# Two reorderings in the attention loop of a transformer block: GpSimd's halves of group 1 ahead of its dispatch, and VectorE's level-1 exponents of group 2 between residual and normalisation

## The chip, the cores and the metric

The kernel runs on one core of a Trainium2 chip. The metric is the device time of one execution in microseconds (us). Five engines work side by side and meet through semaphores: TensorE (PE, matmul, with PEld for its weight loads), VectorE (DVE), ScalarE (ACT), GpSimd (POOL) and SyncE (SP, which starts DMAs). Each engine runs its own instructions in the order in which they are written.

## The reference, cut to what matters

One transformer block on x of 8 batches x 512 tokens x 256 features, float32. A modulation computed from `c` gives six rows per batch. The attention has 16 heads of 64 and is hierarchical: exact within blocks of 16 tokens, and on averaged queries and keys at five coarser levels. A mixture of 8 experts with top 2 follows.

```python
h = _layernorm(x) * (1 + ca) + sa
qkv = h @ w_qkv.T;  q = q * DIM_HEAD ** -0.5
for _ in range(num_levels):                 # pairs of positions
    q = q.reshape(..., -1, 2, 64).mean(2);  k = likewise;  v = v.reshape(..., -1, 2, 64).sum(2)
...
S = S - S.max(-1, keepdims=True);  A = jnp.exp(S)      # per block of 16, at each level
y = A @ v;  Av = A.sum(-1)                             # added up over the levels
out = Ysum / (Asum + EPS)[..., None]
x = x + ga * (out @ w_out.T + b_out)
h = _layernorm(x) * (1 + cb) + sb
scores = softmax(h @ router_w);  w, idx = top_k(scores, 2)
x = x + gb * (sum_k w_k * expert_k(h) + bias)
```

## The kernel before

The kernel has an attention part, a loop over batches, and behind it an expert part over 72 tiles of 128 dispatched rows. Only the first is touched.

**Stages of the loop.** `over_batches` runs `body(b)` for b = 0 to 9 on every engine. Iteration b does the attention of batch b (`head(b)`, b up to 7), the second half of batch b - 1 (`tail(b)`, b = 1 to 8: division by the sums, output projection, residual, second layer norm) and the last of batch b - 2 (`late(b)`: routing, positions, dispatch of the rows to the experts' buffers in DRAM). Batch b has four groups g of four heads, and each engine goes through g = 0 to 3.

**Group work.** PE makes queries and keys (L892, four jobs of 128x512 in `pA`), ACT evacuates them (L674) to `qT`, `kT`; PE makes the values (L909), and the level-0 scores in `pS` (`scores`, L914). POOL adds neighbouring positions of `qT` and `kT` down to the coarse levels: `pool_qk(b, g)`, 14 instructions of L498 and L503. PE makes scores from these (`pooled_scores`, also L914). "Level 1" in the code of DVE and ACT means all those coarse levels together. DVE forms the exponents (`exponents`: scale and mask L1219, maximum L1226, subtraction L1229, twice, for e = 0 and 1; 256 columns at level 0 and 128 at level 1), ACT takes the exponential (L694), DVE sums (L1239) and transposes (`weights`, L1246 to L1257), and PE multiplies by the values (`products`, L976).

**Tail work.** In group 1 DVE turns the sums of the batch before into reciprocals (`sums`: L1262 to L1271), ACT copies the high half, and L1274 subtracts it to give the low half `den_l` (16x512). PE spreads the two over the heads (`broadcast_sums`, eight pairs L1002, L1003, in two PSUM banks), and DVE multiplies (`divide`, L1282, eight times). ACT and DVE (L1286) split the results, and PE projects them in group 2 (L1012), in two halves. DVE's `residual` forms x2 and its statistics (L1296 to L1179), POOL's `rstd` (L486, L488) takes the power -1/2, and DVE's `normalise2` (L1309) waits for it. POOL's `modulate2` (L554, L557) follows, and PE transposes the result in group 3 (L1021). POOL's `residual` (L549, 128x1024, a sum `xr` + bias row) is a preparation for DVE's L1300. `dispatch(b - 2)` is eight indirect DMAs from POOL (L568), by the slots that DVE writes in group 0 (L1393). `pool_h(b + 1)` halves the next batch's input, which DVE splits into high and low parts (`split_inputs`, L1402).

**What orders the work.** All orders are written out by hand, as calls in `body`. POOL's in an iteration from 2 to 7: pool_qk 0, dispatch, residual, pool_qk 1, rstd of the next batch's first norm, pool_qk 2, rstd of the second norm, modulate2, pool_qk 3, pool_h. PE's in each group: queries and keys, a piece of the tail or late work, a third of the values, scores, the rest of the values, products of the group before, more tail work, pooled scores. The waits that matter:

```python
def pool_qk(b, g):      pool.wait_ge(s_pe, job(b, g, 3) + 1);  pool.wait_ge(s_sc[1], 2 * step)
def dispatch(b):        pool.wait_ge(s_sl, needed);  pool.wait_ge(s_h2, b + 1)
def scores(b, g):       pe.wait_ge(s_mk[1], 4 * step)      # level-1 masks (L1219) of the group before
def pooled_scores:      pe.wait_ge(s_mk[0], 2 * step + 2);  pe.wait_ge(s_qk, 12 * step + 12)
def broadcast_sums(b):  pe.wait_ge(s_dl, b + 1)            # L1274
def normalise2(b):      dve.wait_ge(s_rs2, b + 1);  dve.wait_ge(s_disp, 16 * TOPK * TT * b)
```

Of the kernel before, what the change touches and what calls it, by code (L numbers as in the profile page):

```python
# [66 lines left out]
def some(count):  # L67

    return not (isinstance(count, int) and count <= 0)
# [23 lines left out]
def job(b, g, i):  # L93
    return b * JOBS + (KD + 7 * g + i)


def build(nc, x, cT, wmod, wqkv, wout, b_out, router, w13, w2, ffn_bias, consts, sel, out):
# [6 lines left out]
    with ctx:  # L104
# [237 lines left out]
        def head(b):  # L342

            return not (isinstance(b, int) and b >= BATCH)

        def tail(b):

            return not (isinstance(b, int) and not 1 <= b <= BATCH)

        def late(b):  # L350

            return not (isinstance(b, int) and b < 2)

        def following(b):
            return not (isinstance(b, int) and b >= BATCH - 1)
# [122 lines left out]
        def _(pool):  # L478
# [18 lines left out]
            def halve(dst, src, s):  # L497
                nc.gpsimd.tensor_tensor(dst[:, :, :], src[:, :, 0::2], src[:, :, 1::2], ALU.add).then_inc(s, 1)  # L498

            def halve_part(dst, lo, n, src, block, s):  # L500

                pairs = src[:, :, 0:64 * n].rearrange("p k (n r s) -> p k n r s", r=32, s=2)[:, :, :, 16 * block:16 * block + 16, :]
                nc.gpsimd.tensor_tensor(dst[:, :, lo:lo + 16 * n].rearrange("p k (n r) -> p k n r", r=16),  # L503
                                        pairs[:, :, :, :, 0], pairs[:, :, :, :, 1], ALU.add).then_inc(s, 1)
# [18 lines left out]
            def pool_qk(b, g):  # L523
                step = b * GROUPS + g
                pool.wait_ge(s_pe, job(b, g, 3) + 1)
                if some(2 * step):
                    pool.wait_ge(s_sc[1], 2 * step)
                done = 12 * step
                halve(qP[0], qT, s_qk)
                halve(kP[0], kT, s_qk)  # L530
                halve_part(qC, 0, 8, qT, 1, s_qk)
                pool.wait_ge(s_qk, done + 2)
                halve(qP[1], qP[0], s_qk)
                halve(kP[1], kP[0], s_qk)
                halve_part(qC, P, 4, qP[0], 1, s_qk)
                pool.wait_ge(s_qk, done + 5)
                halve(qP[2], qP[1], s_qk)
                halve(kP[2], kP[1], s_qk)
                halve_part(qC, P + 64, 2, qP[1], 1, s_qk)
                pool.wait_ge(s_qk, done + 8)  # L540
                halve(kP[3], kP[2], s_qk)
                halve_part(qC, P + 96, 1, qP[2], 1, s_qk)
                halve_part(qC, P + 112, 1, qP[2], 1, s_qk)

            def residual(b):

                pool.wait_ge(s_xres, 16 * (b + 1))
                pool.wait_ge(s_rows, 16 * (b + 1))
                nc.gpsimd.tensor_tensor(xr[:, :, :], xr[:, :, :],  # L549
                                        rows[:, 1:2, :].broadcast_to([P, TT, D]), ALU.add).then_inc(s_xrb, 1)  # L550
# [35 lines left out]
            def body(b):  # L586
                if head(b):
                    if not tail(b):
                        pool_h(0)
                    pool_qk(b, 0)  # L590
                if late(b):
                    dispatch(b - 2)
                if tail(b):
                    residual(b - 1)
                if head(b):
                    pool_qk(b, 1)
                    if following(b):
                        rstd(b + 1, mv1, rstd1, s_mv1, s_ve1, s_rs1)
                    pool_qk(b, 2)
                elif tail(b):  # L600


                    pool.wait_ge(s_y, 2 * BATCH * GROUPS)
                    pool.wait_ge(s_qk, 12 * BATCH * GROUPS)
                    pool.wait_ge(s_xrb, BATCH)
                    nc.gpsimd.memset(w2_raw[FTAIL:P, 5 * D:6 * D], 0.0).then_inc(s_pad, 1)
                    pool.wait_ge(s_pad, 1)
                if tail(b):
                    rstd(b - 1, mv2, rstd2, s_mv2, s_ve2, s_rs2)
                    if head(b):  # L610
                        modulate2(b - 1)
                if head(b):
                    pool_qk(b, 3)
                    if following(b):
                        pool_h(b + 1)
# [553 lines left out]
        def _(dve):  # L1169
# [119 lines left out]
            def residual(b):  # L1289

                dve.wait_ge(s_xrb, b + 1)
                if some(16 * b):
                    dve.wait_ge(s_x2st, 16 * b)
                for half in range(2):
                    dve.wait_ge(s_op, 2 * b + half + 1)
                    v.tensor_tensor(x2[:, 2 * half:2 * half + 2, :],  # L1296
                                    pM[:, half, :].rearrange("p (t n) -> p t n", n=D),
                                    rows[:, 0:1, :].broadcast_to([P, 2, D]), ALU.mult).then_inc(s_xg, 1)
                dve.wait_ge(s_xg, 2 * b + 2)
                v.tensor_tensor(x2[:, :, :], x2[:, :, :], xr[:, :, :], ALU.add).then_inc(s_x2, 1)  # L1300
                dve.wait_ge(s_x2, b + 1)
                stats(b, x2, bn2, mv2, s_bn2, s_mv2)

            def normalise2(b):
                dve.wait_ge(s_rs2, b + 1)
                if some(16 * TOPK * TT * b):
                    dve.wait_ge(s_disp, 16 * TOPK * TT * b)
                for t in range(TT):
                    last = v.tensor_scalar(h2[:, t, :], x2[:, t, :], mv2[:, t, 0:1], rstd2[:, t:t + 1],  # L1309
                                           ALU.subtract, ALU.mult)  # L1310
                last.then_inc(s_xn2, 1)
# [130 lines left out]
            def body(b):  # L1442
                if tail(b):
                    keep_sums(b - 1)
                if isinstance(b, int) and b == 0:
                    split_pooled(b)
                if late(b):
                    choose(b - 2)
                for g in range(GROUPS):
                    if g == 1 and tail(b):  # L1450
                        sums(b - 1)
                    if g == 2 and tail(b):
                        low_results(b - 1, 1)
                        if not head(b):
                            first_expert_low()
                    if head(b):
                        exponents(b, g, 0)
                    if g == 1 and tail(b):
                        divide(b - 1)
                    if g == 3 and following(b):  # L1460
                        split_inputs(b + 1)
                    if head(b):
                        weights(b, g, 0)
                    if g == 1 and tail(b):
                        low_results(b - 1, 0)
                    if g == 3 and tail(b):
                        keep_residual(b - 1)
                    if g == 0 and isinstance(b, int) and b == 0:
                        for group in range(2, GROUPS):
                            low_wqkv(group)  # L1470
                    if g == 2 and isinstance(b, int) and b == 0:
                        for part in (den_h, den_l):
                            for half in range(2):
                                last = v.tensor_copy(part[:, half * D:(half + 1) * D], zrow[:, :])
                            last.then_inc(s_wol, 1)
                        dve.wait_ge(s_woh, 2)
                        v.tensor_tensor(wout_l, wout_sb[:, :, :], f32(wout_h), ALU.subtract).then_inc(s_wol, 1)
                    if g == 0 and late(b):
                        slots(b - 2)
                    if g == 1 and following(b):  # L1480
                        stats1(b + 1)
                    if g == 2:
                        if following(b):
                            normalise1(b + 1)
                        if tail(b):
                            residual(b - 1)
                            normalise2(b - 1)
                            if not head(b):
                                modulate_last(b - 1)
                    if head(b):  # L1490
                        exponents(b, g, 1)
                        if g == GROUPS - 1 and following(b):
                            split_pooled(b + 1)
                        weights(b, g, 1)
# [194 lines left out]
```

## Time and profile before

| | |
|---|---|
| three runs | 1443.08, 1445.80, 1445.95 us (median 1445.8) |
| profiled execution | 1442.4 us, span 1440.6 us, mean granted clock of PE 0.924 |
| PE busy | 1214.2 us (84%) |
| DVE busy | 945.1 us (66%) |
| POOL busy | 582.0 us (40%) |
| ACT busy | 429.6 us (30%) |
| loop iterations 1 to 7 | from about 95 to 783 us, some 98 us each |
| in this stretch of 688 us | PE busy 599.5, DVE 601.3, POOL 318.8, ACT 235.4 us |

Busy times say where an engine is loaded, not where it delays another. For that the timelines are read side by side: a row of a timeline gives the start from the span's begin in us, the duration in us, the engine, the line, the operation, what it writes and reads, and how many instructions are merged in the row; in square brackets, how long the engine idled before it and who released it. A duration that is long for its shape is an instruction that was held up after it was issued.

### The profile page before, as it was taken

What the parts mean: (1) busy time and instruction counts of PE and PEld (TensorE: products, weight loads), DVE (VectorE), ACT (ScalarE), POOL (GpSimd) and SP (SyncE); (2) the same over time, 40 slices, a digit from 0 to 9 for tenths busy, and PEclk for the clock granted to TensorE, in tenths of its full rate; (3) what the DMA queues carried; (4) which work ended last, traced back from release to release, by engine and by line L of the source; (5) the groups of instructions that cost most, each with busy time, mean ns of one, the idle gap of its engine ahead of it and who ended that gap; (6) DMA issues with size and microseconds to landing.
All of it is one profiled execution on the core that took longest, in us unless ns stands there. A gap on an engine that the chain in (4) does not pass through costs nothing.

```text
span 1440.6 us, 39287 instructions
## 1 busy us (share of the span) xinstructions
PE 1214.2 (84%) x14456; PEld 1108.5 (77%) x14457; DVE 945.1 (66%) x2400; ACT 429.6 (30%) x733; POOL 582.0 (40%) x694
## 2 busy tenths in 40 slices
PE   5988997979879979989796527999999999999930
PEld 4876886868768868868685427999999999999930
DVE  5998888998888888989878553333333333333336
ACT  3453433423423424333232212222222222222200
POOL 4452544552543455445513231050422513506645
PEclk9999998989989989989898758999999999999965
DMA  5310030030300300301201231121221221214338
GB/s 181 104 50 2 2 123 5 30 97 2 96 30 1 97 30 2 126 2 41 72 2 45 93 133 34 38 96 40 98 99 36 96 96 36 100 37 120 102 96 258
DMA packets 70206, 99.11 MB, mean 69 GB/s; under 512 B 6544, under 2 KB 62496, under 8 KB 68816
## 3 DMA queue, kind: packets, MB, share of 16 engines
q1 hardware_dynamic: 51472, 58.25, 12.6%
q0 software_dynamic: 8256, 29.76, 6.0%
q10 hardware_dynamic: 10368, 9.44, 1.9%
q8 instruction: 92, 1.51, 0.4%
q14 instruction: 18, 0.15, 0.0%
HBM read 60.55 MB, written 36.88 MB: 68 GB/s over the span
## 4 chain that ended last, share of the span: by engine, by line
PE 59%; DVE 27%; issue 7%; POOL 3%; ACT 2%; DMA 1%; DVEq 0%; POOLq 0%; SPq 0%; ACTq 0%
PE pM L1126 11%; PE pA L1113 10%; PE pS L1113 10%; PE pA L909 5%; DVE AT L1246 5%; PE pM L1012 4%; PE pY L976 4%; PE pA L892 4%; PE pY L1137 3%; PE pS L914 2%; DVE den L1271 2%; PE pM L1002 2%; DVE sm L1219 2%; DVE AT L1249 2%; DVE sm L1229 2%
## 5 line engine op out<-in xcount | busy, mean ns | idle before, releaser
L1582 DVE TENSOR_TENSOR YT<-pS,YT 128x704 f32<-128x704 f32 x72 | 64.2, 891 | 199.8 <-ACT YT L834 199.8
L674 ACT ACTIVATE work<-pA 128x512 f32<-128x512 f32 x224 | 131.4, 594 | 206.6 <-PE pA L892 149.8
L892 PE MATMUL pA<-hT_h,big 128*128 128x512 f32 x512 | 170.6, 404 | 5.8 <-ACT work L674 4.0
L1126 PE MATMUL pM<-big,hT_h 128*128 x864 | 160.3, 286 | 6.0 <-issue 4.0
L1113 PE MATMUL pA<-big,hC_h 128*128 x576 | 146.4, 336 | 1.1 <-DVE hC_l L1569 1.1
L1126 PEld LDWEIGHTS pM<-big,hT_h 128*128 128x128 f32 x864 | 134.9, 189 | 11.5 <-issue 9.5
L1113 PE MATMUL pS<-big,hC_h 128*128 x576 | 139.8, 325 | 0.0
L1246 DVE STREAM_TRANSPOSE AT<-sm 32x256 f32<-32x256 f32 x256 | 111.2, 434 | 29.3 <-PE pY L976 23.2
L1126 PE MATMUL pM<-big,hT_l 128*128 x432 | 121.6, 281 | 0.0
L892 PEld LDWEIGHTS pA<-hT_h,big 128*128 128x128 f32 x512 | 96.7, 189 | 31.0 <-ACT work L674 4.8
L1574 DVE TENSOR_TENSOR hT_l<-pY,hT_h 128x768 fp32r<-128x768 f32 x72 | 68.9, 958 | 75.5 <-ACT hT_h L677 75.5
L834 ACT ACTIVATE YT<-pA 128x704 f32<-128x704 f32 x72 | 54.7, 760 | 212.8 <-PE pS L1113 212.8
L568 POOL DMA_INDIRECT dispatched_rows<-h,slot x64 | 62.7, 980 | 132.6 <-DVE slot L1393 115.5
L1012 PE MATMUL pM<-big,YN_h 128*128 128x256 f32 x512 | 98.1, 294 | 15.9 <-DVE YN_l L1286 15.9
L677 ACT ACTIVATE hT_h<-pY 128x768 fp32r<-128x768 f32 x72 | 58.6, 814 | 156.8 <-PE pY L1137 156.8
L909 PE MATMUL pA<-big,hT_h 128*128 128x256 f32 x512 | 100.9, 295 | 0.9 <-issue 0.9
L892 PE MATMUL pA<-hT_l,big 128*128 128x512 f32 x256 | 101.7, 397 | 0.0
L1113 PEld LDWEIGHTS pS<-big,hC_h 128*128 128x128 f32 x576 | 101.3, 189 | 0.0
L486 POOL TENSOR_SCALAR rstd<-mv 128x4 f32<-128x4 f32 x16 | 3.7, 229 | 240.7 <-DVE mv L1179 240.7
L694 ACT ACTIVATE sm<-sm 128x128 f32<-128x128 f32 (+1 forms) x128 | 45.1, 363 | 183.9 <-DVE sm L1229 183.6
L1113 PEld LDWEIGHTS pA<-big,hC_h 128*128 128x128 f32 x576 | 98.2, 191 | 1.5 <-issue 1.5
L1012 PEld LDWEIGHTS pM<-big,YN_h 128*128 128x128 f32 x512 | 82.5, 198 | 20.8 <-DVE YN_l L1286 19.6
(213 smaller groups left out, 3066.4 us busy)
## 6 DMA issues: line engine op xcount, KB each, us to landing
expert_rows<-zrow SPq DMA_DIRECT2D x8, 1152.0 KB, 6.7
YT<-dispatched_rows SPq DMA_DIRECT2D x72, 128.0 KB, 2.1
expert_rows<-YT ACTq DMA_DIRECT2D x72, 128.0 KB, 1.7
work<-w POOLq DMA_DIRECT2D x6, 1408.0 KB, 7.3
x_sb<-x SPq DMA_DIRECT2D x8, 512.0 KB, 7.4
xr<-x SPq DMA_DIRECT2D x8, 512.0 KB, 7.6
rows<-mod_rows SPq DMA_DIRECT2D x8, 512.0 KB, 8.8
x_after_attention<-x SPq DMA_DIRECT2D x8, 512.0 KB, 3.1
```

The lines of the kernel that those rows point to most:

```text
L568: nc.gpsimd.indirect_dma_start(xs_dram, bass.IndirectOffsetOnAxis(ap=slot[:, k, t:t + 1], axis=0), h2[:, t, :], None).then_inc(s_disp, 16)
L674: nc.scalar.activation(dst, src, ACT.Copy).then_inc(s_pe, 1)
L677: nc.scalar.activation(dst, src, ACT.Copy).then_inc(s, 1)
L892: last = mm(pA[:, (KD + 7 * g + i) % 2, :], still, moving, start=(k == 0 and m == 0), stop=(k == KD - 1 and m == 2))
L909: last = mm(pA[:, (KD + 7 * g + 4 + i) % 2, (u % 2) * 4 * DH:(u % 2 + 1) * 4 * DH], still, moving, start=(k == 0 and m == 0), stop=(k == K ...
L976: last = mm(dst, val, src, start=(u == 0), stop=(u == UNITS - 1), skip_group_check=True)
L1012: last = mm(pM[:, half, t * D:(t + 1) * D], still, moving, start=(c == 0 and m == 0), stop=(c == 7 and m == 2))
L1113: last = mm(p13[half // 2][:, half % 2, 0:FF // 2], still, moving, start=(k == 0 and m == 0), stop=(k == KD - 1 and m == 2))
L1126: last = mm(pXY[:, 1, 0:D], still, moving, start=(c == 0 and m == 0), stop=(c == FC - 1 and m == 2))
L1246: v.transpose(AT[q, e, 0:2 * TT, quad * 32:(quad + 1) * 32], flat[:, 0:2 * TT, :]).then_inc(s_at, 1)
L1574: v.tensor_tensor(hid_l, pH[:, :, 0:3 * P].rearrange("p a (c n) -> p a c n", c=3), f32(hid_h), ALU.subtract).then_inc(s_hT, 1)
L1582: v.tensor_tensor(hh[:, :, :], p13[1][:, :, 0:FF // 2], gg[:, :, :], ALU.mult).then_inc(s_mu, 1)
```

## The change

Two edits. On POOL `pool_qk(b, 1)` is called ahead of `dispatch(b - 2)` and POOL's `residual(b - 1)` instead of behind them. On DVE, in group 2 of iterations 1 to 7, `exponents(b, 2, 1)` is called between DVE's `residual(b - 1)` and `normalise2(b - 1)` instead of behind `normalise2`. No instruction is added, removed or altered.

```diff
@@ GpSimd, body(b)
                     pool_qk(b, 0)
+                if head(b):
+                    pool_qk(b, 1)
                 if late(b):
                     dispatch(b - 2)
                 if tail(b):
                     residual(b - 1)
                 if head(b):
-                    pool_qk(b, 1)
                     if following(b):
                         rstd(b + 1, mv1, rstd1, s_mv1, s_ve1, s_rs1)
                     pool_qk(b, 2)
@@ VectorE, body(b), group 2
                         if tail(b):
                             residual(b - 1)
+                            if head(b):
+                                exponents(b, g, 1)
                             normalise2(b - 1)
                             if not head(b):
                                 modulate_last(b - 1)
                     if head(b):
-                        exponents(b, g, 1)
+                        if g != 2 or not tail(b):
+                            exponents(b, g, 1)
                         if g == GROUPS - 1 and following(b):
                             split_pooled(b + 1)
                         weights(b, g, 1)
```

## Rows read from the trace of the kernel before

**Rows 1.** The page, the chain that ended last, by engine
```profile
PE 59%; DVE 27%; issue 7%; POOL 3%; ACT 2%; DMA 1%; DVEq 0%; POOLq 0%; SPq 0%; ACTq 0%
```

**Rows 2.** Timeline of PE, b = 2, start of the sums' broadcast
```profile
221.11 0.77 PE L1002 MATMUL pM<-big,sel_p 128*128 128x512 f32 x1 [5.27 <-issue]
```

**Rows 3.** Timeline of DVE, L1274 in b = 1, 2, 7 and 8
```profile
122.48 0.68 DVE L1274 TENSOR_TENSOR big<-den,big 16x512 fp32r<-16x512 f32 x1 [0.76 <-ACT big L677]
...
216.53 4.49 DVE L1274 TENSOR_TENSOR big<-den,big 16x512 fp32r<-16x512 f32 x1 [0.77 <-ACT big L677]
...
713.03 4.12 DVE L1274 TENSOR_TENSOR big<-den,big 16x512 fp32r<-16x512 f32 x1 [0.76 <-ACT big L677]
...
796.42 0.68 DVE L1274 TENSOR_TENSOR big<-den,big 16x512 fp32r<-16x512 f32 x1 [0.77 <-ACT big L677]
```

**Rows 4.** Timeline of POOL, beside L1274 in b = 2 and b = 8
```profile
216.12 2.36 POOL L549 TENSOR_TENSOR xr<-xr,rows 128x1024 f32<-128x1024 f32 x1
...
220.41 1.07 POOL L503 TENSOR_TENSOR qC<-work 128x256 f32<-128x256 f32 x1
...
796.17 0.96 POOL L568 DMA_INDIRECT dispatched_rows<-h,slot  x1 [0.30 <-issue]
```

**Rows 5.** Timeline of PE, level-0 scores of group 3, b = 1 and 7
```profile
169.65 1.31 PE L914 MATMUL pS<-work 64*32 64x32 f32 x128 [1.87 <-DVE sm L1219]
...
764.03 1.16 PE L914 MATMUL pS<-work 64*32 64x32 f32 x112 [1.83 <-DVE sm L1219]
```

**Rows 6.** Timeline of PE, pooled scores of group 1, b = 1, 2 and 7
```profile
131.95 0.76 PE L914 MATMUL pS<-kP,qC 64*32 64x32 f32 x64
...
230.65 0.76 PE L914 MATMUL pS<-kP,qC 64*32 64x32 f32 x64
...
726.50 0.76 PE L914 MATMUL pS<-kP,qC 64*32 64x32 f32 x64
```

**Rows 7.** Timeline of ACT, fourth evacuation of group 1, b = 2
```profile
205.63 0.60 ACT L674 ACTIVATE work<-pA 128x512 f32<-128x512 f32 x1 [0.81 <-PE pA L892]
```

**Rows 8.** One line, L1282: ns min/median/max, then first and last start
```profile
L1282 DVE TENSOR_TENSOR YT<-pM,YT x64: 673/690/693, 125.6 to 804.2; 128x512 f32<-128x512 f32 x64
```

**Rows 9.** Timeline of DVE, level-1 exponents of groups 0 and 1, b = 2
```profile
205.08 0.41 DVE L1219 SCALAR_TENSOR_TENSOR sm<-pS,cst 128x64 f32<-128x64 f32 x2
...
206.81 0.29 DVE L1229 TENSOR_TENSOR sm<-sm,mx 128x128 f32<-128x128 f32 x1
...
240.30 0.29 DVE L1229 TENSOR_TENSOR sm<-sm,mx 128x128 f32<-128x128 f32 x1
...
241.27 1.07 DVE L1229 TENSOR_TENSOR sm<-sm,mx 128x128 f32<-128x128 f32 x1
```

**Rows 10.** Timeline of POOL, group 1; ends of pool_qk(b, 3), b = 1, 2, 7
```profile
176.96 0.43 POOL L503 TENSOR_TENSOR qC<-qP 128x32 f32<-128x32 f32 x2
...
240.12 1.05 POOL L488 TENSOR_TENSOR rstd<-rstd,halfneg 128x4 f32<-128x4 f32 x1
241.15 1.04 POOL L498 TENSOR_TENSOR qP<-work 128x512 f32<-128x512 f32 x1
...
275.60 0.44 POOL L503 TENSOR_TENSOR qC<-qP 128x32 f32<-128x32 f32 x2
...
771.35 0.44 POOL L503 TENSOR_TENSOR qC<-qP 128x32 f32<-128x32 f32 x2
```

**Rows 11.** Timeline of DVE, statistics and normalise2, b = 2
```profile
261.84 0.37 DVE L1179 BATCH_NORM_AGGREGATE mv<-bn 128x2 f32<-128x6 f32 x4
263.85 1.38 DVE L1309 TENSOR_SCALAR h<-x,mv,rstd 128x256 f32<-128x256 f32 x4 [1.64 <-POOL rstd L488]
```

**Rows 12.** Timeline of PE, pooled scores of group 3, b = 1, 2, 7
```profile
180.14 0.76 PE L914 MATMUL pS<-kP,qC 64*32 64x32 f32 x64
...
277.89 0.76 PE L914 MATMUL pS<-kP,qC 64*32 64x32 f32 x64
...
773.38 0.76 PE L914 MATMUL pS<-kP,qC 64*32 64x32 f32 x64
```

## Prediction

> **What bounds the kernel now.** I read the page first: the chain that ended last lies 59% on TensorE (PE) and 27% on VectorE (DVE) [rows 1], so a microsecond is worth something where one of the two waits for the other. GpSimd (POOL) is hardly on the chain, but it can hold VectorE up. The loop over batches ends with b = 7 at about 783 us; the expert stage behind it is not touched. So I laid the timelines of PE, DVE, POOL and ACT of iteration b = 2 side by side, and then those of the other iterations; they repeat.
>
> Two stalls of PE matter in every iteration. The first is in group 1: PE idles 5.27 us ahead of the broadcast of the sums (L1002), which needs the low half of the reciprocals, DVE's L1274 [rows 2]. L1274 works on 16x512 and takes 0.68 us in b = 1, but 4.49 us in b = 2 and 4.12 us in b = 7; the four between look the same [rows 3]. In b = 2 it is issued at 216.53 us, while POOL has begun the residual sum L549 at 216.12; POOL goes straight on into the halves of group 1 and L1274 ends at 221.02, inside POOL's third instruction after L549 (L503, from 220.41) [rows 3, 4]. In b = 1 there is no dispatch, POOL is idle there, and there is no delay. The second stall is in group 2: PE waits 1.83 to 2.0 us ahead of the level-0 scores of group 3 (L914), in all seven iterations 1 to 7, of which the first and the last stand in [rows 5]. It waits for the mask instructions (L1219) of the level-1 exponents of group 2, which DVE begins only behind normalise2.
>
> **Part A, POOL's order in group 1.** Nothing is added or removed. The 14 instructions of pool_qk(b, 1) move ahead of the 8 indirect DMAs of the dispatch and the residual sum. In b = 1 only the residual moves; the dispatch exists in b = 2 to 7, six times.
>
> Gain. From the start of L1274 to the end of the sums' broadcast (the pooled scores, L914, start next on PE) b = 1 takes 131.95 - 122.48 = 9.47 us; b = 2 takes 230.65 - 216.53 = 14.12 and b = 7 takes 726.50 - 713.03 = 13.47 [rows 3, 6]. The six have a mean of 13.52, so 4.05 us each, 24.3 us in all, if after the change DVE meets a POOL that doesn't disturb it, as in b = 1. The difference is more than L1274's own 3.4 to 3.8, since the following exponents also become free. What POOL then does is the dispatch: the halves can start when ACT has evacuated the fourth job of group 1, at 205.63 + 0.60 = 206.23 us [rows 7], take some 6.5 us, and the eight DMAs follow from about 213 to 223 us. That covers L1274 at 216.5. Does a dispatch disturb it? In b = 8 L1274 starts at 796.42, inside an indirect DMA of 796.17 to 797.13, and takes 0.68 us [rows 3, 4]. The residual sum then falls on the divisions L1282; they read PSUM and one SBUF tensor, and all 64 of them take 673 to 693 ns, though POOL computes beside some [rows 8].
>
> Cost. The halves now meet the level-1 exponents of group 0. The second L1229 starts at 206.81 (0.29 us) [rows 9], when POOL's first instruction, of 1.05 us, has run for some 0.5 us. The nearest row is L1229 at 241.27, which met the same instruction (qP, POOL from 241.15) and took 1.07 us, 0.78 more [rows 9, 10]. Lowest: it gets in when that instruction ends, 0.5 us lost. Highest: it fares as L1274 and gets in only after the third, 2.2 us lost. This is on the path (exponents, sums, reciprocals, PE), so it counts six times: 3 to 13 us. I take 0.6 each, 3.6 us, by the nearest row. The transposes, reduces and the sums from PSUM that follow have no second SBUF input, and L1282's constancy says that these pass.
>
> The Trainium skill (SBUF — State Buffer, "Who interferes with whom") states that a VectorE instruction with two SBUF inputs contends with a GpSimd instruction that reads SBUF, through an exclusive lock held for the full instruction. That two-input instructions are the ones hit, the trace agrees (0.68 against 4.49 us); by "one instruction" alone the cost here would be 3 us, while L1274 waited through more than one.
>
> What is moved past: the dispatch comes about 7 us later. Its slots were ready at 206, its rows are next overwritten by normalise2 at 263.85 [rows 11], some 40 us after the new end. The residual sum ends at about 225.5, and DVE reads it at about 259. The POOL task behind it, the reciprocal roots for the next batch, starts at 240. All of that is cover enough. The wait of pool_qk(b, 1) for ACT now stands ahead of the dispatch, and costs 0.3 us there, for nothing. Part A: 24.3 - 3.6 = 20.7 us.
>
> **Part B, DVE's order in group 2.** Now DVE ends the statistics at 262.21, idles 1.64 us for the reciprocal roots from POOL, and starts normalise2 at 263.85 [rows 11]. The exponents put in between take, undisturbed, from 205.08 to 207.10, 2.02 us [rows 9]. Their pooled scores are on PSUM since 259. So they fill the 1.64 us, and normalise2 comes 0.38 us later. Do they collide with POOL's power instruction? The first L1229 at 240.30 ran its 0.29 us inside such an instruction (240.12 to 241.17) [rows 9, 10]: no.
>
> Gain. PE's wait ahead of the scores of group 3 goes: the masks are through at about 263.6, and PE arrives at 266.3. Seven waits add up to 13.6 us, the first 1.87 and the last 1.83 [rows 5]. Behind it DVE has more slack: the same exponents stood beside POOL's two modulations, and the weights and transposes come about 4 us earlier, so DVE isn't late for PE's products.
>
> Cost. What is late next is POOL. It does modulate2, pool_qk(b, 3) and, for the next batch, pool_h, in that order behind normalise2. PE needs pool_qk(b, 3) for its pooled scores, and these now come up to 2 us sooner. Slack today: b = 1 180.14 - 177.39 = 2.75, b = 2 277.89 - 276.04 = 1.85, b = 7 773.38 - 771.79 = 1.59 us [rows 10, 12]; b = 5 is like b = 2, and b = 3, 4, 6 are about 3. POOL comes later by the 0.38 and by what DVE's two-input instructions, the split of the next batch's input above all (2 x 0.68 us), take from it, since they now fall into its halves: 0 to 1.5 us, I take 0.5. With 0.9 us together, b = 2 and 5 wait 0.9 + 1.97 - 1.85 = 1.0 each, b = 7 1.1, the others nothing: 3.1 us. With 0.3 it would be 1.4, with 1.9 some 9.2. Part B: 13.6 - 3.1 = 10.5, between 4.4 and 12.2 us.
>
> **Sum.** 20.7 + 10.5 = 31.2 us. The profiled execution took 1442.4 us, 3.4 under the median of the three runs, 1445.8; that gives 1411.2 on its scale and 1414.6 us against the median. Both gains stay, since PE has work without a gap from each stall to the next and the last iteration hands over to a serial tail (b = 8, 9).
>
> **Rivals.**
> *POOL eats part B.* Its chain behind normalise2 has up to 2 us less room. If DVE's instructions lengthen it by over 1.5 us, PE only swaps the wait for the scores for one for the pooled scores: A alone with B between 0 and 4, about 1423 us. For it: slacks of 1.6 to 1.9 us in three iterations. Against: about 3 in the others. 0.20.
> *The dispatch holds DVE as arithmetic does.* It now lies under L1274 and two L1229: up to 0.96 us each, three times six, 17.3 us less gain, 1432 us. By the Trainium skill's section named above a GpSimd instruction that reads SBUF blocks such an instruction, and the dispatch reads its slots there. The row of b = 8 speaks against it. 0.05.
> *Slower: the burst of halves shuts DVE out to its end.* Then the second L1229 of group 0 waits until 213, about 6 us on the path, 36 in all, and in group 3 the exponents are held as well, which leaves B some 4: 36 - 24.3 - 4 = 8 us slower, 1454 us. It decides from a mean wait of 4.7 us an iteration. Against: no two-input instruction waited beyond POOL's third. 0.04.
> *Nothing to measure.* PE's stalls close but reopen elsewhere in the same iteration (its instruction supply stops it now and then): 1446 us. 0.03.
>
> **How the numbers follow.** My forecast has 0.68. Its own range is A 11 to 21.3 and B 4.4 to 12.2 us, 1412 to 1430, and with 3 us for the scatter of the runs 1407 to 1431. That takes in the first rival and leaves out the slower one, the null and part of the third. A change of under 0.2% (2.9 us) can't be told from none. Faster 0.92, same 0.04, slower 0.04.
>
> **What would show it.** L1274 at 0.7 us in b = 2 to 7, and PE's idle time ahead of L1002 near 2 us instead of 5.3; the second L1229 of group 0 at about 0.9 us; the indirect DMAs behind the halves and still 0.96 us each. DVE no longer idle ahead of normalise2, PE with no wait ahead of the scores of group 3, and a wait of about 1 us ahead of the pooled scores of group 3 in b = 2, 5 and 7. The prediction is wrong if L1229 in group 0 takes over 2.5 us, or if the new wait for POOL is over 1.5 us in most iterations.

## The result, and the profile after

The changed kernel takes 1404.05 us (median of four, 1398.81 to 1410.65) against 1444.78 us before; the ratio is 0.9721, with a 95% interval of 0.9676 to 0.9766. It was measured twice more, with five runs each: 0.971 (0.969 to 0.973) and 0.9722 (0.9702 to 0.9742). So the gain is some 40 us where 31 were forecast, and 1404 lies just below the range of 1407 to 1431.

The profiled execution took 1406.08 us, with a span of 1404.3 us, 36.3 less than before. It lies 2 us above the median, and the profiled execution before lay 2 to 3 us below its own, so that the traces show 36 of the 40 us. In the code after, lines from the first edit to the second carry a number one higher: L1275 is the old L1274, L1003 the old L1002. Two counts of the kernel's description and of the prediction are off: `pool_qk` is 12 instructions in the code and in the trace, not 14, and there are four coarser levels, not five. No step of the argument hangs on them.

The chain that ended last, by engine, in the changed kernel ([rows 1] before): VectorE has lost five points and GpSimd has gained four.

```profile
PE 62%; DVE 22%; POOL 7%; issue 6%; ACT 1%; DMA 1%; POOLq 0%; DVEq 0%; SPq 0%; ACTq 0%
```

**Part A.** One line of the changed kernel, L1275 (ns min/median/max): the low half of the reciprocals now takes 0.68 us in all eight iterations, against up to 4.49 in [rows 3].

```profile
L1275 DVE TENSOR_TENSOR big<-den,big x8: 679/680/680, 121.8 to 759.5; 16x512 fp32r<-16x512 f32 x8
```

DVE's timeline in b = 2, group 0 and then group 1 ([rows 3, 9] before):

```profile
205.17 0.77 DVE L1230 TENSOR_TENSOR sm<-sm,mx 128x128 f32<-128x128 f32 x1
...
215.38 0.68 DVE L1275 TENSOR_TENSOR big<-den,big 16x512 fp32r<-16x512 f32 x1 [0.76 <-ACT big L678]
```

POOL's timeline beside it: the halves, then the dispatch, then the residual sum.

```profile
204.76 1.04 POOL L498 TENSOR_TENSOR qP<-work 128x512 f32<-128x512 f32 x1 [11.56 <-ACT work L675]
...
211.89 1.23 POOL L568 DMA_INDIRECT dispatched_rows<-h,slot  x1 [1.36 <-issue]
...
221.97 2.40 POOL L549 TENSOR_TENSOR xr<-xr,rows 128x1024 f32<-128x1024 f32 x1
```

The second subtraction of group 0 meets the first halves and takes 0.77 us instead of 0.29: that is the price. L1275 runs inside the dispatch undisturbed: that is the gain.

PE's timeline in b = 2, broadcast and pooled scores of group 1 ([rows 2, 6] before):

```profile
216.16 0.48 PE L1003 MATMUL pM<-big,sel_p 128*128 128x512 f32 x1 [1.66 <-issue]
...
224.37 0.76 PE L915 MATMUL pS<-kP,qC 64*32 64x32 f32 x64
```

The wait ahead of the broadcast is 1.66 us, not 5.27, and from L1275 to the pooled scores it is 8.99 us, not 14.12. The profile names no releaser ("issue") for this wait; by the code, `broadcast_sums` stands there for the low half, and the matmul follows its end.

**Part B.** DVE's timeline in b = 2 ([rows 11] before): the exponents fill the idle time, and none of their instructions is held up. From the end of the statistics to normalise2 it is 1.83 us where 1.64 were idle.

```profile
255.68 0.37 DVE L1180 BATCH_NORM_AGGREGATE mv<-bn 128x2 f32<-128x6 f32 x4
255.97 0.38 DVE L1220 SCALAR_TENSOR_TENSOR sm<-pS,cst 128x64 f32<-128x64 f32 x2
...
256.70 0.29 DVE L1230 TENSOR_TENSOR sm<-sm,mx 128x128 f32<-128x128 f32 x1
...
257.68 0.29 DVE L1230 TENSOR_TENSOR sm<-sm,mx 128x128 f32<-128x128 f32 x1
257.88 1.38 DVE L1310 TENSOR_SCALAR h<-x,mv,rstd 128x256 f32<-128x256 f32 x4
```

PE's timeline in b = 2, scores and pooled scores of group 3 ([rows 5, 12] before): the wait ahead of the scores is gone, and one of 1.78 us for GpSimd stands ahead of the pooled scores.

```profile
260.09 1.32 PE L915 MATMUL pS<-work 64*32 64x32 f32 x128
...
271.36 0.93 PE L915 MATMUL pS<-kP,qC 64*32 64x32 f32 x64 [1.78 <-POOL qC L503]
```

What PE waited for between the first and the last low half, 122.48 to 796.42 us before (the line waited with, the releaser, us in total, times, longest):

```profile
PE pM L1002 <- issue: 33.7, 7, 5.9
PE pS L914 <- DVE sm L1219: 14.0, 9, 2.0
...
PE pY L976 <- DVE MG L1257: 7.7, 2, 6.6
PE pA L909 <- issue: 6.5, 3, 3.5
...
PE pA L892 <- ACT work L674: 2.0, 2, 1.1
```

and in the changed kernel, 121.81 to 759.50 us:

```profile
PE pM L1003 <- issue: 18.0, 7, 3.1
PE pS L915 <- POOL qC L503: 12.7, 7, 2.2
...
PE pA L910 <- issue: 4.2, 3, 1.9
PE pY L977 <- DVE MG L1258: 3.2, 1, 3.2
```

The third part of the story is in these two fences: the waits for DVE's transposes (7.7 to 3.2), for ACT's evacuations (2.0 to 0) and the stops of PE's instruction supply (6.5 to 4.2 in this line) also shrank, and PE's busy time in the stretch fell from 580.2 to 573.1 us with the same 8982 matmul instructions. A stop of supply is here an idle time of PE inside a group of matmuls for which the profile shows no releaser; all such stops together, over three lines, make 8.9 us before and 5.5 after (4.5 and 7.0 in two further profiles of the changed kernel). What they have to do with the fetching of instructions is told under the zero fill.

**Segments.** To compare kernels I cut each iteration at four starts on the timelines: the low half (the old L1274), the pooled scores of group 1, the scores of group 3, the pooled scores of group 3, and the next low half. The table has the sums of b = 1 to 7 in us, each from one profile; the three of the changed kernel show that segment IV scatters by 3.4 us and the others by 1.1 or less. The runs in it are told below.

| kernel | I: low half to pooled 1 | II: to scores 3 | III: to pooled 3 | IV: to next low half | all |
|---|---|---|---|---|---|
| before | 90.6 | 263.6 | 71.6 | 248.1 | 673.9 |
| changed | 66.3 | 249.6 | 77.9 | 243.9 | 637.7 |
| part A alone | 66.3 | 263.5 | 72.1 | 248.1 | 650.0 |
| part B alone | 90.1 | 249.5 | 78.2 | 238.9 | 656.6 |
| changed, again | 65.2 | 249.4 | 78.2 | 240.5 | 633.2 |
| changed, third | 65.5 | 249.4 | 78.0 | 241.6 | 634.4 |
| before, modulation cut | 90.7 | 257.3 | 66.8 | 242.4 | 657.2 |
| changed, modulation cut | 66.8 | 249.4 | 65.0 | 245.4 | 626.6 |
| halves 3 before modulation | 66.4 | 249.4 | 79.3 | 253.6 | 648.8 |
| the same, PE turned round | 66.3 | 249.4 | 57.8 | 278.2 | 651.6 |
| fill moved | 65.0 | 251.8 | 78.1 | 240.1 | 634.9 |
| before, residual sum last | 77.1 | 263.8 | 68.3 | 250.8 | 660.0 |

### The profile page after: what moved, and what is told of

Its sections match the earlier page's. It is cut to its first block, busy times and chain, and to the rows that moved or that the text cites. A ratio compares the mean times of both kernels' runs of the same rounds, so it can differ in the third digit from the quotient of the medians.

```text
span 1404.3 us, 39287 instructions
## 1 busy us (share of the span) xinstructions
PE 1207.7 (86%) x14456; PEld 1103.8 (79%) x14457; DVE 906.5 (65%) x2400; ACT 427.9 (30%) x733; POOL 587.1 (42%) x694
## 4 chain that ended last, share of the span: by engine, by line
PE 62%; DVE 22%; POOL 7%; issue 6%; ACT 1%; DMA 1%; POOLq 0%; DVEq 0%; SPq 0%; ACTq 0%
PE pM L1127 11%; PE pA L1114 10%; PE pS L1114 10%; PE pA L910 6%; PE pA L893 5%; DVE AT L1247 5%; PE pM L1013 5%; PE pY L977 4%; PE pY L1138 3%; PE pS L915 2%; DVE den L1272 2%; PE pM L1003 2%; DVE YN_l L1287 1%; POOL kP L498 1%; PE pM L1004 1%
## 5 line engine op out<-in xcount | busy, mean ns | idle before, releaser
L893 PE MATMUL pA<-hT_h,big 128*128 128x512 f32 x512 | 173.7, 410 | 3.4 <-ACT work L675 1.6
L1013 PEld LDWEIGHTS pM<-big,YN_h 128*128 128x128 f32 x512 | 81.9, 196 | 20.7 <-DVE YN_l L1287 19.5
L321 POOL DMA_DIRECT2D work<-w x6 | 3.4, 563 | 224.9 <-PE pM L1127 224.9
L498 POOL TENSOR_TENSOR qP<-work 128x512 f32<-128x512 f32 x32 | 33.6, 1049 | 145.0 <-ACT work L675 145.0
```

What stands on the lines that cost most here:

```text
L893: last = mm(pA[:, (KD + 7 * g + i) % 2, :], still, moving, start=(k == 0 and m == 0), stop=(k == KD - 1 and m == 2))
L1013: last = mm(pM[:, half, t * D:(t + 1) * D], still, moving, start=(c == 0 and m == 0), stop=(c == 7 and m == 2))
```

## The experiments

### Each part alone, and the changed kernel again

Part A alone:

```diff
                     pool_qk(b, 0)
+                if head(b):
+                    pool_qk(b, 1)
                 if late(b):
                     dispatch(b - 2)
                 if tail(b):
                     residual(b - 1)
                 if head(b):
-                    pool_qk(b, 1)
```

> Part A alone: the halves of group 1 ahead of the dispatch, VectorE's order as before. Theory S (the gains are those of two separate sets of waits, as read from the two traces: 24.3 us from L1274 to the end of the broadcast, less 0.5 us in each of six second L1229): 1444.8 - 21.4 = 1423.4 us, the 2.0 us waits of PE ahead of the scores of group 3 all still there. Rival C (the 7 us that the forecast lacked come with any shortening of PE's idle time, through its instruction supply and its clock): 1415 to 1419 us, with fewer or shorter stalls of PE's supply than the 8.9 us of before.

Measured: 1418.68 us against 1443.79, ratio 0.9819 (0.9797 to 0.9841), 25 us. Segment I falls by 24.3 us, as read before the change; the others stand. The waits of 2 us ahead of the scores of group 3 are all there, and the stops of supply are 8.9 us as before. So the mechanism of rival C is wrong for part A, though the time lies in its range of 1415 to 1419. Theory S fell short by a few us: the second L1229 of group 0 was 2.7 us longer in all, and segment IV, in which it lies, is as long as before. By iteration segment IV is up to 1.6 us shorter (b = 6) and up to 1.2 us longer (b = 7) than before, so stops of supply and the clock hide the term. What made up for it isn't settled.

Part B alone:

```diff
                         if tail(b):
                             residual(b - 1)
+                            if head(b):
+                                exponents(b, g, 1)
                             normalise2(b - 1)
...
                     if head(b):
-                        exponents(b, g, 1)
+                        if g != 2 or not tail(b):
+                            exponents(b, g, 1)
```

> Part B alone: the level-1 exponents of group 2 ahead of normalise2, GpSimd's order as before. The prediction's step: 13.6 - 3.1 = 10.5 us, 1434.3 us. Theory S (from the trace of both: 14.1 us less up to the scores of group 3, 6.3 us more up to the pooled scores, since PE there waits 1.7 us for GpSimd in every iteration): 7.8 us, 1437 us. Rival C (closing that 2 us wait also spares PE the slow stretch of clock that follows it, worth 1.4 us in the four iterations that had it, and shortens stalls of supply): 12 to 15 us, 1430 to 1433 us, and the values' matmuls behind the scores of group 3 last 3 us instead of 4.5 in every iteration.

Measured: 1427.62 us, ratio 0.9901 (0.9874 to 0.9927), 16 us, a little beyond rival C and twice theory S. Segment II falls by 14.1 us, III rises by 6.5, and IV falls by 9.3, which no term of the prediction held. Of the two effects of rival C, the first is the clock. The windows of the kernel before (stretch; us, then the busy us of PE, PEld, DVE, ACT and POOL with counts; granted clock, DMA share, GB/s), over the values' matmuls behind the 2 us wait in b = 3 and in b = 2:

```profile
366.70:371.20 4.50, 4.50 (x33) 4.49 (x26) 4.25 (x20) 1.39 (x3) 4.50 (x7) 0.62 0.01 4
269.50:272.70 3.20, 3.20 (x35) 3.04 (x26) 3.05 (x14) 1.40 (x3) 3.20 (x5) 1.00 0.02 5
```

and the same matmuls of the changed kernel in b = 3:

```profile
354.30:357.30 3.00, 3.00 (x32) 3.00 (x26) 2.78 (x13) 0.60 (x1) 2.92 (x3) 1.00 0.02 5
```

A granted clock of 1.00 is the level of 2.4 GHz; 0.62 is a mean over a stretch spent mostly at 1.2. Before, the clock fell after the wait of 2 us in three of the seven iterations (3, 4 and 6), in which segment III is 1.1 to 1.3 us longer than in b = 2; without the wait it stays up there. (In A alone, with the same waits, it was b = 1, 2, 4 and 6.) In b = 1 segment III is 0.9 us longer too, but at full clock: there it is a stop of supply, which no kernel with part B shows.

```profile
172.90 0.28 PE L909 MATMUL pA<-big,hT_h 128*128 128x256 f32 x1 [0.93 <-issue]
```

In B alone neither gained time at this place: PE stands 1.75 to 2.15 us for GpSimd ahead of the pooled scores in every iteration, and what it saves earlier it waits for there. So the range of rival C came nearly true by luck; most of the gain it didn't foresee came in segment IV, from DVE. The other effect, the stops of supply, is below, under the modulation and the fill.

The new wait for GpSimd has a price in clock of its own. In the changed kernel the queries and keys behind it ran at low clock in b = 1, 2, 4 and 6, and took 7.1 to 7.4 us there and 5.9 in b = 3 and 5, some 5.6 us in all. The windows are of b = 2 and of b = 5:

```profile
272.20:279.40 7.20, 7.20 (x33) 5.78 (x27) 4.72 (x12) 2.32 (x5) 3.55 (x8) 0.80 0.55 183
552.20:558.10 5.90, 5.90 (x39) 4.77 (x27) 4.90 (x13) 2.43 (x4) 3.77 (x8) 1.00 0.41 136
```

In the two further profiles of the changed kernel it was two iterations and one, and in B alone none, with waits of the same length. What decides it isn't shown.

The changed kernel again:

> The changed kernel once more, in the same job. Its four runs spread from 1398.8 to 1410.7 us, so the gain is known only to about 6 us. Theory S: 1444.8 - 29.2 = 1415.6 us would be the sum of the two parts alone, and anything lower needs something that neither part gives alone. Rival C: 1404 us, as measured, and the sum of the gains of the two parts alone lies near 40 us.

Measured: 1402.05 us, ratio 0.971 (0.969 to 0.973), 42 us. The parts alone give 25 and 16, so they add up, and theory S, with 29 us, is short in both parts: 21.4 us against 25 in A, 7.8 against 16 in B.

### GpSimd's halves of group 3 ahead of the modulation

```diff
                     rstd(b - 1, mv2, rstd2, s_mv2, s_ve2, s_rs2)
-                    if head(b):
-                        modulate2(b - 1)
                 if head(b):
                     pool_qk(b, 3)
+                if tail(b) and head(b):
+                    modulate2(b - 1)
+                if head(b):
...
```

> The changed kernel with one more reordering on GpSimd: pool_qk(b, 3) ahead of modulate2(b - 1). If GpSimd's lateness is what took back part B (PE waits 1.7 to 2.2 us for it ahead of the pooled scores of group 3, seven times, 12.7 us), this wait goes and the time falls by 6 to 12 us below the changed kernel. Rival: the halves now sit where the modulation was, the modulation ends 6 us later and PE waits for it ahead of its transposes (L1021 on the old numbers): no gain, within 3 us of the changed kernel.

Measured: 1415.22 us, ratio 0.98 (0.9778 to 0.9822): 13 us slower than the changed kernel, worse than the rival said. PE's timeline in b = 1, 2 and 3 (L1023 is the old L1021, the transposes of h2):

```profile
177.23 1.09 PE L1023 MATMUL pM<-cst,h 128*128 128x128 f32 x8 [1.70 <-POOL h L557]
...
272.36 1.09 PE L1023 MATMUL pM<-cst,h 128*128 128x128 f32 x8 [1.76 <-POOL h L557]
...
365.50 1.09 PE L1023 MATMUL pM<-cst,h 128*128 128x128 f32 x8 [1.76 <-POOL h L557]
```

The wait kept its size and moved one step ahead. In segment IV a price came on top: the supply stops are back at 9.2 us, from 4.5 to 7.0, PE waits 0.3 us for DVE's split of the next input in five iterations, and 1.1 us for ACT in b = 5. The clock is not that price: the queries and keys ran low in b = 2, 4 and 6, at 0.80 in b = 2, and the changed kernel has the same there.

With PE's order turned round as well:

```diff
-                        if g == 3:
-                            transposed_h2(b - 1)
                     if head(b):
                         pooled_scores(b, g)
+                    if g == 3 and tail(b):
+                        transposed_h2(b - 1)
```

> The changed kernel with GpSimd's pool_qk(b, 3) ahead of modulate2(b - 1), as in the run that came out slower, and with TensorE's order in group 3 turned round to match: the pooled scores ahead of the transposes of h2. In that earlier run the wait for GpSimd only moved from the pooled scores to the transposes (1.6 to 1.8 us, 3.0 in b = 7) and TensorE's clock was low after it. By the traces the halves would now end near the time at which TensorE has finished the products, and the modulation 5 us after, against transposes that come 0.8 us after the products. Theory: each of TensorE's two steps still meets GpSimd's end, so the wait stays with the transposes, now 1 to 4 us: 1405 to 1415 us. Rival: the wait shrinks under 0.5 us, seven times 1.8 us less than the changed kernel, 1388 to 1394 us.

Measured: 1413.93 us, ratio 0.9805 (0.9785 to 0.9825), beside the changed kernel in the same job:

> The changed kernel a third time, as the yardstick of the run beside it: 1402 us within 3 us, with TensorE's wait of 1.7 to 1.9 us ahead of the pooled scores of group 3 in b = 1 to 6 and 2.1 in b = 7.

Measured: 1402.9 us, ratio 0.9722 (0.9702 to 0.9742), with waits of 1.77 to 1.78 us and 2.16 in b = 7. In the kernel turned round the pooled scores never wait, and the transposes wait 0.8 to 1.1 us (2.4 in b = 7), but the split of the next input comes late for the next step. Its waits of PE, 122 to 775 us:

```profile
PE pM L1023 <- POOL h L557: 8.4, 7, 2.4
...
PE pA L894 <- DVE hT_l L1404: 6.0, 6, 1.0
```

and the queries and keys that follow both, in b = 2, ran at a mean clock of 0.63:

```profile
274.55:283.00 8.45, 8.45 (x24) 6.69 (x25) 7.55 (x20) 2.31 (x4) 2.25 (x7) 0.63 0.25 83
```

They take 8.65 us from the first start to the last end, where they take 5.8 at full clock and 7.1 in b = 2 of the changed kernel. But b = 3 and 5 took 7.3 and 7.4 us, and b = 1, 4 and 6 kept the full clock. So two waits of 1 us close together cost more clock than one of 1.8 in this one iteration; in all it is 5.8 us here, and 5.6 and 1.6 in the first and the third profile of the changed kernel. More than there are also the waits, 14.4 us in all instead of 12.7, and the stops of supply, 9.6 us instead of 4.5 to 7.0. How the rest of the 11 us is made up isn't settled.

### The modulation cut down

`modulate2` works on 128x8 instead of 128x1024, in both of its instructions; that part of the computation is left out.

```diff
-                nc.gpsimd.tensor_tensor(h2[:, :, :], h2[:, :, :],
-                                        rows[:, 2:3, :].broadcast_to([P, TT, D]), ALU.mult).then_inc(s_hm, 1)
+                nc.gpsimd.tensor_tensor(h2[:, 0:1, 0:8], h2[:, 0:1, 0:8],
+                                        rows[:, 2:3, 0:8], ALU.mult).then_inc(s_hm, 1)
...
```

On the changed kernel:

> The changed kernel with GpSimd's two modulations cut from 128x1024 to 128x8 elements each (the routing then sees nearly unmodulated rows; this part is left out). It frees GpSimd 4.6 us ahead of pool_qk(b, 3). If the wait of 1.7 to 2.2 us ahead of the pooled scores is what B has left on the table: it is gone in all seven iterations, and the time falls by 12.7 us or a little more (the clock), to 1387 to 1391 us. If another wait (the evacuations, the split of the input) stands right behind it: under 6 us.

Measured: 1394.62 us against 1441.71, ratio 0.9665 (0.965 to 0.968), some 7 us below the changed kernel. Segment III falls by 13 us, as expected, so the wait for GpSimd is what had stood there. But IV is 1.5 to 5 us longer than in the three profiles of the changed kernel: the stop of supply in b = 3 is back at 3.49 us, and in b = 7 PE waits 7.1 us for DVE instead of 3.2. Nearly half of what the shorter GpSimd chain returns is lost again behind it: the low half starts when DVE comes to it, and a PE that is earlier waits elsewhere.

On the kernel before:

> The kernel before with the same two modulations cut to 128x8 (left out as well). The order is the old one, but the subtraction L1229 between the two mask instructions no longer meets GpSimd's modulation, which held it 1.6 us. Theory P (most of the 2 us wait of TensorE ahead of the scores of group 3 was that collision, not the order): the wait falls to about 0.4 us and the time by 20 us or more, more than part B gave. Rival O (the wait comes from the order: behind the 1.64 us idle and the 1.38 us normalise2): the wait stays above 1.5 us, and the gain stays under 12 us.

Measured: 1426.16 us, ratio 0.9886 (0.9867 to 0.9905), 16 us, between the theories. PE's timeline, scores of group 3, b = 1 and 2:

```profile
169.82 1.30 PE L914 MATMUL pS<-work 64*32 64x32 f32 x128 [1.00 <-DVE sm L1219]
267.24 1.30 PE L914 MATMUL pS<-work 64*32 64x32 f32 x128 [1.11 <-DVE sm L1219]
```

The wait is 1.0 to 1.1 us, from 2.0: about one half was the collision of the first L1229 with the modulation, the other half the order. And segment IV falls by 5.7 us with the old order. In it b = 2 takes 34.8 us and b = 5 34.9, against 36.7 and 37.2 before; with part B alone they take 34.8 and 34.9 too. These were the two iterations where PE stood 0.93 and 1.09 us for ACT. What the two kernels share is that DVE isn't held up by the modulation. So DVE's lateness after group 2 reached PE in b = 2 and 5, and part B removed it there.

### The zero fill moved

The changed kernel, with the fill behind the first half of the projection:

```diff
-                if head(b):
+                if head(b) and not tail(b):
                     sp.dma_start(ys_dram[bass.ds(b * FILL, FILL), :]...
...
+                    if head(b):
+                        sp.wait_ge(s_op, 2 * b - 1)
+                        sp.dma_start(ys_dram[bass.ds(b * FILL, FILL), :]...
```

> The changed kernel, with one DMA moved: the zero fill of 1152 KB at the start of each iteration (1 to 7) waits for the first half of the projection in group 2 instead. In the traces TensorE stops inside the values' matmuls of group 0 for as long as the burst of loads and stores at the start of an iteration lasts (before, b = 3: stopped 389.6 to 393.1 us, burst about 382 to 393; changed: stopped 377.5 to 379.1, burst 369 to 379). Theory D (TensorE's instructions are fetched behind that burst; part B gains some 4 us because the burst comes 1.7 us earlier against TensorE): with 3.3 us less in the burst the remaining supply stalls of group 0, 4.0 to 5.5 us in all, fall under 1.5 us, and the time by 4 to 8 us, to about 1396 to 1399 us. Rival (the stalls are a matter of place in the instruction stream, not of the burst): stalls as before, 1403 us within 2 us; or they turn up in group 2, where the fill now runs.

Measured: 1401.25 us, ratio 0.9724 (0.9703 to 0.9745), no different from the changed kernel. The stop in b = 3 is gone (3.49 us before, 1.64 in the changed kernel). It was inside one group of matmuls, and ended with the burst: windows of the kernel before, then of the changed one, over the stop, show the DMA engines 91% and 83% busy.

```profile
389.60:393.10 3.50, 0.01 (x2) 0.00 (x1) 3.19 (x10) 0.81 (x3) 0.00 (x0) 1.00 0.91 322
```

```profile
377.50:379.10 1.60, 0.00 (x0) 0.00 (x0) 1.47 (x6) 0.00 (x0) 0.00 (x0) 1.00 0.83 310
```

But a new stop of 1.81 us came in group 2 of b = 5, beside the moved fill, and those of b = 1 (1.30 us) and b = 6 (1.95) stayed; the last begins after the burst has ended. All stops together still take 5.7 us, where theory D wanted under 1.5, so D as it was stated is wrong. In one of three profiles of the changed kernel the stop of b = 3 was only 0.30 us as well, so a single absence is weak evidence; the new one in b = 5, seen in no other profile, is stronger.

The traces say more of the stops. The DMA queue q8, of kind "instruction", carries packets of 16 KB, 71 of them between the first and the last low half of the kernel before, at a median distance of 8.4 us. All 63 stops of the twelve profiles, from 0.16 to 3.51 us long, end 1.2 to 1.65 us behind the end of such a packet. For the stop of b = 3 in the kernel before, this is the queue in 390.3 to 391.5 us, 1.6 us before PE goes on:

```profile
q8 instruction: 1, 0.02, 5.6%
```

A spread of half a microsecond in 63 cases leaves little room for chance: PE most likely stops there for its next block of instructions. The trace doesn't say which engine a packet is for. The packet behind the stop of b = 6 began while the burst still ran or had just ended (654.30 us with the fill moved, with the DMA engines 93% busy in the 2 us ahead of it), so the burst may have delayed it too; but other stops, as those of b = 1 at 208 us, have no burst near. How long a packet had been asked for isn't in the trace.

### The residual sum last, in the old order

```diff
                 if late(b):
                     dispatch(b - 2)
+                if head(b):
+                    pool_qk(b, 1)
                 if tail(b):
                     residual(b - 1)
                 if head(b):
-                    pool_qk(b, 1)
```

> The kernel before with GpSimd's order in group 1 changed to dispatch, pool_qk(b, 1), residual. L1274 is then issued when GpSimd is in the first halves (128x512, 1.05 us each) instead of in the residual sum. If an instruction of VectorE gets in at the end of the GpSimd instruction in progress, L1274 takes up to 1.7 us; if it has to let pass as many as it did before (it got in behind the second after the one in progress), 2.5 to 3.2 us.

Measured, one run: 1428.03 us against 1441.71. L1275 (the old L1274) took 1.30 to 2.18 us in b = 2 to 7. DVE and POOL in b = 2:

```profile
216.94 2.18 DVE L1275 TENSOR_TENSOR big<-den,big 16x512 fp32r<-16x512 f32 x1 [0.76 <-ACT big L678]
```

```profile
216.52 1.05 POOL L498 TENSOR_TENSOR qP<-work 128x512 f32<-128x512 f32 x1
217.52 1.04 POOL L498 TENSOR_TENSOR kP<-work 128x512 f32<-128x512 f32 x1
```

It ended at 219.12, half a microsecond behind the end of kP, so it let the instruction in progress and one more pass. In four iterations it was issued inside qP, in two (b = 3 and 6, 1.30 us) inside kP; its end followed kP in all six. Neither expectation fits fully: it isn't always the end of the instruction in progress, and it is never the third. In the kernel before, too, L1274 came in behind kP and ahead of L503 in all six iterations. The shorter L1229 of group 0 (128x128), issued inside qP, did come in right behind qP. So it may be the kind of the two instructions that decides, and not the count; no run tries that. Segment I falls by 13.5 us: over half of part A's gain comes from keeping the residual sum off L1274.

## Why the prediction was wrong, and where it was right

The direction, and the two stalls that the edits remove, were right; the size was short by 9 us in the medians and 5 in the profiled executions. By the parts alone 4.4 us of it are in A (25.1 for 20.7, interval 23 to 29) and 5.7 in B (16.2 for 10.5, interval 10.5 to 18). By its own sign, a new wait for POOL of over 1.5 us in most iterations, the prediction was wrong. Its range has a slip besides: 1412 to 1430 with 3 us to either side is 1409 to 1433, not 1407 to 1431; the measured time lies below both.

*Part A, gain:* forecast 24.3 us, measured 24.3 in segment I, in the changed kernel and in A alone. Taking b = 1 as the picture of a quiet GpSimd was right.

*Part A, cost, a failed step:* forecast 0.6 us for the second L1229 in each of six iterations, 3.6 in all; it was 0.77 - 0.29 = 0.48 in b = 2, 2.9 in all, and no other instruction there was held. The dispatch didn't disturb L1275. But in A alone the term isn't found in the end time. Beside part B a trace of it is: segment IV of b = 5 takes 34.86 us with B alone, and 35.23 to 35.26 in four profiles with both parts. Where A alone made up for the delay of L1229 stays open.

*Part B, gain:* forecast 13.6 us, measured 14.1 in segment II. Normalise2 came 0.19 us later, not 0.38.

*Part B, GpSimd's lateness:* forecast waits of 1 us in three iterations, 3.1 in all; measured 1.7 to 2.2 in all seven, 12.7. Two things were misread. First, pool_qk(b, 3) takes 7.1 us (264.15 to 271.22 in b = 2) instead of 6.0; that is 1.1 of collisions, where 0.5 was taken. Second, the slack of about 3 us in b = 1, 3, 4 and 6 was not slack. In 3, 4 and 6 it held 1.1 to 1.3 us lost to PE's low clock behind the very wait that the change removes, and in b = 1 a stop of supply of 0.93 us. When the wait went, PE came about 3 us sooner, not 2. The net of both, segment III, is a loss of 6.3 us (6.5 in B alone). The first rival's wait thus came true in all iterations, but it didn't eat part B. The new wait was also priced without the low clock behind it, some 5.6 us in the first profile of the changed kernel and none in B alone.

*Part B, the failed step:* "Behind it DVE has more slack", priced at nothing. Segment IV gave 9.3 us in B alone, and 4.2, 7.6 and 6.5 in the three profiles of the changed kernel, which hold the delays of L1229 and the low clock as well. In B alone, read off the timelines: 1.9 and 2.4 us in b = 2 and 5, where PE had waited for ACT behind a late DVE; 2.5 us in b = 7, where PE waits for DVE's transposes with nothing left to cover it (6.65 us before, 3.28 with B alone); and 2.6 us in the other four, 1.6 of it the shorter stop of supply in b = 3. The cut modulation, in the old order, shows the pieces of b = 2 and 5 too, but not that of b = 7, where the wait stays at 7.05 us. So for b = 7 the cause within part B isn't tried separately. Part of the 9.3 us is likely the other side of segment III: what PE now waits for GpSimd it no longer waits for DVE and ACT. With both parts and the modulation cut, where the wait for GpSimd is gone, the one for DVE in b = 7 is back at 7.1 us. The two segments together fell by 2.7 us in B alone, where a loss of 3.1 was forecast. Two errors of opposite sign thus stand in the sum of part B, and its miss is smaller than that of the second alone by luck.

*Sum for part B:* 14.1 - 6.5 + 9.3 = 16.9 us, near the 16 measured, against 10.5.

*Rivals:* that the dispatch holds DVE as arithmetic does is excluded by 0.68 us in all seven iterations (2 to 8) in which L1275 is issued inside one of its DMAs. A small effect is on record: in the kernel before, the first L1229 of group 0 took 0.34 to 0.37 us instead of 0.29 in b = 3 to 7, where the first indirect DMA began with it. That the burst shuts DVE out is excluded by the 0.77 us. The Trainium skill (SBUF — State Buffer, "Who interferes with whom") counts a two-input instruction of VectorE as contending with GpSimd's reads of SBUF; the arithmetic of GpSimd did that here (up to 4.49 us for 0.68), its indirect DMAs didn't in any of the seven.

## What to carry to other kernels

Of two orders with the same work, choose the one in which GpSimd's long arithmetic doesn't lie under VectorE's two-input SBUF instructions where another engine waits for them; put indirect DMAs there instead. Before a slack is counted on, look at the granted clock within it: time that TensorE spends slow behind a wait goes with the wait, and the engine that was just in time is then late. A new wait can bring the low clock back behind it. An engine "with more slack" deserves a price: look in every iteration, the last above all, for a place where that slack had been negative.

## What the runs showed of the hardware

An instruction of VectorE with two SBUF inputs that meets a row of GpSimd's arithmetic waits for the instruction in progress and sometimes for one or two more: 0.68 us of work took 1.30 to 2.18 us when issued in the first halves, and 3.62 to 4.49 when issued in the residual sum, and came in behind kP in all twelve cases. Issued inside an indirect DMA it took 0.68. A wait of 1.8 to 2.0 us on TensorE was followed by a stretch at low clock in three iterations of seven before and in four in A alone, and one of 1.7 to 1.9 us in one, two or four of six in three profiles of the changed kernel; the same queries and keys then took 7.1 to 7.4 us instead of 5.9. TensorE stopped for up to 3.5 us inside a group of matmuls (8.9 us in all before, 4.5 to 7.0 after), and each of the 63 stops ended 1.2 to 1.65 us behind a packet of 16 KB on the instruction queue; one of them lay in a burst of loads and stores at 310 to 320 GB/s, others had no burst near.
